# Masked softmax attention on one core: later first tiles, a spread split of V, earlier bounds, and nine of twelve tiles of three row blocks through the crossbar

## The chip, the cores and the metric

One core of one Trainium2 chip. The metric is the device time of one launch in microseconds (us). Before the change it is 937.62 us, the median of 3 runs (933.77 to 938.78).

## What is computed

```python
h = jnp.maximum(_layernorm(x, axis=-1), 0.0)                    # x: 6144 x 128, f32
anchor_adj = jnp.einsum('md,de,ne->mn', h, weight, input)       # input (V): 6144 x 128
scores = jnp.where(adj > 0, anchor_adj, NEG_PAD)                # adj: 6144 x 6144, int32, 0.26% ones
atten = jax.nn.softmax(scores / TEMPERATURE, axis=1)
x = x + atten @ input
```

## The kernel before

**Tiling.** The 6144 rows are 48 row blocks r of 128 rows, two of which make a pair j. The 6144 columns are 6 units u of 1024 columns; a unit has two tiles a = 0, 1 of 512 columns. So a row block has 12 tiles. All float32 products are made of float16 halves: a value is split into a high half and the remainder.

**Steps.** After a preparation the engines run programs that are written out by hand against a common counter G, the step; a row block has 12 steps, and step G computes the scores of row block G // 12, columns 512 (G % 12) onward. Each engine executes its own list strictly in order. The steps order the lists; they are no clock, and an engine can be some steps ahead of another as far as the semaphores let it. Row block 0's scores (steps 0 to 11) are made inside the preparation. Constants are first steps of a stage relative to 12 r: `EXP` 12, `SPLIT` 13, `TURN` 16, `PV_PE` 19, `PV_DMA` 27.

For one tile or unit the stages are:

- SP (SyncE) loads a row block of adj, 3 MB, into one of three slots (`load_adj`, L320 to 329), once the masks of the row block that had the slot are used up.
- VectorE (DVE) turns adj into a mask in place (`make_mask`, L800), each even step.
- TensorE (PE) makes the scores of a step with three matmuls (`scores`, L503 to 505). Two PSUM buffers of a unit each alternate; a buffer is free when `add_mask` has read it.
- DVE adds the mask, writes `probs` (12 slots of a unit) and takes the maximum (`add_mask`, L826), each odd step; after the sixth unit `row_max` gives the exponent's bias.
- ScalarE (ACT) takes the exponent (`exponent`, L649), one unit each even step from step 12 r + 12.
- The probabilities must then be transposed. `crosses(r, u, a)` (L99) chooses the way of a tile:
  - The PE way: PE transposes (`turn_tile`, L515, step 12 r + 16 + 2 u + a), ACT casts the high half (`split_hi`, L631), DVE makes the remainder (`split_lo`, L847), three steps later PE multiplies with V (`multiply_tile`, L540 and L542, eight matmuls).
  - The crossbar way: ACT casts the high half (`plane_hi`, L641, step 12 r + 13 + 2 u), GpSimd (POOL) makes the remainder (`plane_lo`, L434), SP issues a transposing DMA (`turn_planes`, L336), and 14 or 15 steps after the split PE multiplies (step 12 r + 27 + 2 u + a).
  - Before the change the crossbar takes a == 1 of each unit, and both tiles of u == 2 in odd row blocks: 6 and 7 tiles by turns.

**Rings.** Crossbar tiles are numbered d in order. `plane_hi(d)` waits until tile d - 6 has landed (`PLANE_RING` 6, L638); `turn_planes(d)` waits until PE has multiplied tile d - 9 (`TURNED_RING` 9, L335). SP issues loads of adj, loads of x, crossbar transposes and stores of the result from one list, in its order; at a step the load of adj stands ahead of the transposes.

**Orders within a step.** ACT: `split_hi`, `exponent`, `split_v`, `plane_hi`, `scale_h`. DVE: `make_mask`, `split_lo`, `v_last`, `add_mask`, `row_max`, `finish`. So a `plane_hi` that waits for a landing holds up the `split_hi` of later steps on ACT, and a `split_lo` that waits for `split_hi` holds up the masks on DVE.

**The preparation.** For each unit of V: DVE takes its largest magnitude (`unit_of_v_max`), PE adds these over the partitions (`add_v_magnitudes`, L561), DVE makes scales from the bound (`scale_u`, L762 to 770), PE transposes V and multiplies it with the weight, ACT and POOL split the product. After the last unit `scale_v` (five dependent small instructions, L783 to 788) gives V's own scale. V's split into halves happens later, at the steps of `SPLIT_V`: for a unit below `V_BY_POOL` ACT makes two passes (L683, L685) and POOL four instructions (`v_remainder`, L426); for the others ACT makes one pass (L687) and DVE the remainder (`v_last`, L854) one step later. The slot of adj in which V stands is free for the load of row block 4 after that.

The rings and waits around the change, in the kernel's words:

```python
act.wait_ge(planes_turned[e % TURNED_RING], 16 * (e // TURNED_RING + 1))     # L638, e = d - PLANE_RING
sp.wait_ge(pv_done, place[dma_tiles[d - TURNED_RING]] + 1)                   # L335
if G == (HALF * (adj_before[r] + 1) + 1 if adj_before[r] is not None else STEPS + 3):   # L356
```

Of the kernel before, what the change touches and what calls it, by code (L numbers as in the profile page):

```python
# [38 lines left out]
def gnn_attention(nc, x, adj, inp, weight, out):  # L39
# [33 lines left out]
    SPLIT_V = {HALF: 0, HALF + 1: 1, HALF + 3: 2, HALF + 7: 3, HALF + 9: 4, HALF + 11: 5}  # L73
    V_BY_POOL = 3
# [9 lines left out]
    assert FINISH - 2 * STEPS < Q_TURN < Q_SCALE < PV_PE  # L84
# [8 lines left out]
    def pair_at(G, first):  # L93

        j, odd = divmod(G - first, STEPS)
        if odd == 0 and 0 <= j < PAIRS:
            yield j

    def crosses(r, u, a):  # L99

        if r == RB - 1:
            return a == 1 and u < UNITS - 2
        return a == 1 or (r % 2 == 1 and u == 2)

# [7 lines left out]
    order = sorted((HALF * r + (PV_DMA if crosses(r, u, a) else PV_PE) + PER_UNIT * u + a, r, u, a)  # L112
                   for r, u, a in tiles)
# [6 lines left out]
    for G in range(1, STEPS * PAIRS, 2):  # L120
        for due, s, owner in [e for e in busy if e[0] <= G]:
            busy.remove((due, s, owner))
            free.append((s, owner))
        r, u = G // HALF, (G % HALF) // 2
        slot[r, u], old[r, u] = free.pop(0)
        busy.append((HALF * r + TURN + PER_UNIT * (u + 1), slot[r, u], (r, u)))
# [7 lines left out]
    with ExitStack() as ctx:  # L134
# [146 lines left out]
        def tile_of(r, u, a):  # L281
            return probs[:, slot[r, u], a * TILE:(a + 1) * TILE].rearrange("p (c k) -> p c k", c=CH_TILE)
# [12 lines left out]
        def _(sp):  # L295
# [57 lines left out]
            for G in range(END):  # L353
                j, g = divmod(G, STEPS)
                for r in range(2, RB):
                    if G == (HALF * (adj_before[r] + 1) + 1 if adj_before[r] is not None else STEPS + 3):  # L356
                        load_adj(r)
                for a in range(PER_UNIT):
                    for r, u in at(G, SPLIT, PER_UNIT, UNITS):
                        if crosses(r, u, a):  # L360
                            turn_planes(r, u, a)
# [3 lines left out]
                for jj in pair_at(G, FINISH + 1):  # L365
                    store_out(jj)
# [3 lines left out]
        def _(pool):  # L370
# [71 lines left out]
            for G in range(HALF, END):  # L442
                j, g = divmod(G, STEPS)
                if SPLIT_V.get(G, UNITS) < V_BY_POOL:
                    v_remainder(SPLIT_V[G])
                for a in range(PER_UNIT):
                    for r, u in at(G, SPLIT, PER_UNIT, UNITS):
                        if crosses(r, u, a):
                            plane_lo(r, u, a)
                if j >= 1 and g == NORMALISE and j < PAIRS - 1:  # L450
                    normalise(j + 1)
                if g == Q_SCALE + 1 and j < PAIRS - 1:
                    split_h(j + 1)

        @block.tensor
        def _(pe):
# [26 lines left out]
            def scores(r, k):  # L483
# [69 lines left out]
            def add_v_magnitudes(u):  # L553
                pe.wait_ge(v_max_done, u + 1)
                if u == 1:
                    pe.wait_ge(wt_copied, 1)
                if u == 2:
                    pe.wait_ge(h_scaled, 2)
                if u >= 3:
                    pe.wait_ge(masked_done, u - 2)  # L560
                nc.tensor.matmul(ps_bound(u), ones[:], magnitude[:, u:u + 1], start=True, stop=True  # L561
                                 ).then_inc(v_bound_ready, 1)
# [18 lines left out]
            for u in range(UNITS):  # L581
                project_v(2 * u)
                if u >= 1:
                    add_v_magnitudes(u)
                for h in (2 * u, 2 * u + 1):
                    if h > 2 * u:
                        project_v(h)
                    if h + 2 < HALF:
                        transpose_v(h + 2)
                    if h >= 2:  # L590
                        scores(0, h - 2)
            scores(0, HALF - 2)
            scores(0, HALF - 1)
            for G in range(HALF, END):
# [3 lines left out]
                for a in range(PER_UNIT):  # L598
                    for r, u in at(G, TURN + a, PER_UNIT, UNITS):
                        if not crosses(r, u, a):  # L600
                            turn_tile(r, u, a)
                for a in range(PER_UNIT):
                    for r, u in at(G, PV_DMA + a, PER_UNIT, UNITS):
                        if crosses(r, u, a):
                            multiply_tile(r, u, a)
                for a in range(PER_UNIT):
                    for r, u in at(G, PV_PE + a, PER_UNIT, UNITS):
                        if not crosses(r, u, a):
                            multiply_tile(r, u, a)
# [4 lines left out]
        def _(act):  # L614
# [82 lines left out]
            for G in range(HALF, END):  # L697
                j, g = divmod(G, STEPS)
                for a in range(PER_UNIT):
                    for r, u in at(G, TURN + a, PER_UNIT, UNITS):  # L700
                        if not crosses(r, u, a):
                            split_hi(r, u, a)
# [4 lines left out]
                for a in range(PER_UNIT):  # L707
                    for r, u in at(G, SPLIT, PER_UNIT, UNITS):
                        if crosses(r, u, a):
                            plane_hi(r, u, a)  # L710
# [4 lines left out]
        def _(dve):  # L715
# [178 lines left out]
            unit_of_v_max(1)  # L894
            for u in range(1, UNITS):
                scale_u(u)
                if u + 1 < UNITS:
                    unit_of_v_max(u + 1)
# [3 lines left out]
                if u == UNITS - 1:  # L902
# [3 lines left out]
                    scale_v()  # L906
# [4 lines left out]
            for G in range(HALF, END):  # L911
# [7 lines left out]
                for a in range(PER_UNIT):  # L919
                    for r, u in at(G, TURN + a, PER_UNIT, UNITS):  # L920
                        if not crosses(r, u, a):
                            split_lo(r, u, a)
# [6 lines left out]
                for jj in pair_at(G, FINISH):  # L929
                    finish(jj)  # L930
# [19 lines left out]
```

## Time and profile before

| | us |
|---|---|
| median of 3 runs (lowest, highest) | 937.62 (933.77, 938.78) |
| the profiled execution, its own time | 932.22 |
| its span in the trace | 930.4 |
| PE busy | 903.6 (97%) |
| DVE busy | 869.5 (93%) |
| ACT busy | 711.5 (76%) |
| POOL busy | 518.7 (56%) |

The profile has the busy time of each engine, the groups of instructions with the mean duration of one, the idle time before them and what ended it, and for DMAs the time from issue to landing. Records of neighbouring instructions overlap by some hundredths to some tenths of a microsecond, so what an instruction costs its engine is best read as the distance of two starts. TensorE's granted clock is given as a share of 2.4 GHz. The profiled execution is 5.4 us below the median of the runs shown.

### The profile page before, as it was taken

What the parts mean: (1) busy time and instruction counts of PE and PEld (TensorE: products, weight loads), DVE (VectorE), ACT (ScalarE), POOL (GpSimd) and SP (SyncE); (2) the same over time, 40 slices, a digit from 0 to 9 for tenths busy, and PEclk for the clock granted to TensorE, in tenths of its full rate; (3) what the DMA queues carried; (4) which work ended last, traced back from release to release, by engine and by line L of the source; (5) the groups of instructions that cost most, each with busy time, mean ns of one, the idle gap of its engine ahead of it and who ended that gap; (6) DMA issues with size and microseconds to landing.
All of it is one profiled execution on the core that took longest, in us unless ns stands there. A gap on an engine that the chain in (4) does not pass through costs nothing. (4 is left out here: it accounts for less than half of the span.)

```text
span 930.4 us, 20986 instructions
## 1 busy us (share of the span) xinstructions
PE 903.6 (97%) x7539; PEld 666.2 (72%) x7539; DVE 869.5 (93%) x1613; ACT 711.5 (76%) x1245; POOL 518.7 (56%) x563
## 2 busy tenths in 40 slices
PE   7769999999999999999999999999999999999997
PEld 4346767777777777777777777777777777777776
DVE  5888988999999999999999999999999999999994
ACT  5687776877787787777777877877877778778775
POOL 4576646466375465574664664755645646646431
PEclk9989999999999999999999999999999999999999
DMA  9569999999999999999999999999999999999853
GB/s 312 227 163 301 299 270 255 273 289 266 262 278 305 261 260 316 253 270 256 295 268 251 305 286 260 262 307 249 262 295 288 262 265 294 268 257 283 206 95 68
DMA packets 344888, 242.88 MB, mean 261 GB/s; under 512 B 327761, under 2 KB 337233, under 8 KB 338769
## 3 DMA queue, kind: packets, MB, share of 16 engines
q1 hardware_dynamic: 344784, 241.55, 101.3%
q8 instruction: 60, 0.98, 0.4%
q14 instruction: 44, 0.35, 0.1%
HBM read 157.35 MB, written 3.15 MB: 172 GB/s over the span
## 5 line engine op out<-in xcount | busy, mean ns | idle before, releaser
L434 POOL TENSOR_TENSOR planes<-probs,planes 128x512 f16<-128x512 f32 x309 | 379.9, 1238 | 361.4 <-ACT planes L641 361.4
L826 DVE CUSTOM_DVE_ANT_0 probs<-ps_scores,adj_in,s_unscale 128x1024 f32<-128x1024 f32 x288 | 366.1, 1271 | 6.6 <-PE ps_scores L505 2.7
L649 ACT ACTIVATE probs<-probs,exp_bias 128x1024 f32<-128x1024 f32 x288 | 331.7, 1152 | 10.0 <-DVE exp_bias L841 10.0
L807 DVE TENSOR_SCALAR adj_in<-adj_in 128x1024 f32<-128x1024 int32 x288 | 285.5, 991 | 0.0
L631 ACT CAST pt_hi<-ps_pt 128x512 f16<-128x512 f32 x267 | 155.9, 584 | 152.0 <-PE ps_pt L515 151.6
L540 PE MATMUL ps_out<-v_pair,planes_t 128*128 128x256 f16 x1236 | 237.1, 273 | 0.0
L503 PE MATMUL ps_scores<-ut_hi,h_hi 128*128 128x512 f16 x576 | 219.0, 380 | 9.9 <-DVE unit_max L826 8.1
L542 PE MATMUL ps_out<-v_pair,planes_t 128*128 128x128 f16 x1236 | 220.6, 219 | 0.0
L504 PE MATMUL ps_scores<-ut_lo,h_hi 128*128 128x512 f16 x576 | 218.8, 380 | 0.0
L505 PE MATMUL ps_scores<-ut_hi,h_lo 128*128 128x512 f16 x576 | 218.7, 380 | 0.0
L641 ACT CAST planes<-probs 128x512 f16<-128x512 f32 x309 | 188.7, 618 | 36.0 <-DMA planes_t<-planes 27.7
L540 PE MATMUL ps_out<-v_pair,pt_hi 128*128 128x256 f16 x1068 | 205.5, 273 | 5.4 <-DVE pt_lo L847 5.2
L847 DVE TENSOR_TENSOR pt_lo<-ps_pt,pt_hi 128x512 f16<-128x512 f32 x267 | 181.5, 680 | 30.0 <-ACT pt_hi L631 29.9
L542 PE MATMUL ps_out<-v_pair,pt_lo 128*128 128x128 f16 x1068 | 191.1, 219 | 0.0
L515 PEld LDWEIGHTS ps_pt<-ident,probs 128*128 128x128 f32 x1068 | 132.9, 141 | 53.6 <-ACT probs L649 3.3
L515 PE MATMUL ps_pt<-ident,probs 128*128 128x128 f32 x1068 | 160.8, 273 | 3.1 <-ACT probs L649 2.8
L540 PEld LDWEIGHTS ps_out<-v_pair,pt_hi 128*128 128x128 f16 x1068 | 104.7, 98 | 45.8 <-DVE pt_lo L847 5.3
L540 PEld LDWEIGHTS ps_out<-v_pair,planes_t 128*128 128x128 f16 x1236 | 120.9, 98 | 15.9
L542 PEld LDWEIGHTS ps_out<-v_pair,planes_t 128*128 128x128 f16 x1236 | 121.0, 98 | 8.4
L542 PEld LDWEIGHTS ps_out<-v_pair,pt_lo 128*128 128x128 f16 x1068 | 104.7, 98 | 26.7 <-issue 0.2
L505 PEld LDWEIGHTS ps_scores<-ut_hi,h_lo 128*128 128x128 f16 x576 | 56.4, 98 | 68.3 <-issue 0.6
L503 PEld LDWEIGHTS ps_scores<-ut_hi,h_hi 128*128 128x128 f16 x576 | 56.4, 98 | 24.8 <-DVE unit_max L826 12.3
(72 smaller groups left out, 487.7 us busy)
## 6 DMA issues: line engine op xcount, KB each, us to landing
adj_in<-adj SPq DMA_DIRECT2D x47, 3072.0 KB, 11.2
planes_t<-planes SPq DMA_TRANSPOSE x309, 3.8
adj_in<-v SPq DMA_DIRECT2D x6, 512.0 KB, 7.4
adj_in<-adj SPq DMA_DIRECT2D x6, 512.0 KB, 8.2
y<-out_sb SPq DMA_DIRECT2D x24, 128.0 KB, 2.6
x_in<-x SPq DMA_DIRECT2D x5, 512.0 KB, 4.0
x_in<-x SPq DMA_DIRECT2D x1, 384.0 KB, 7.7
x_in<-x SPq DMA_DIRECT2D x1, 128.0 KB, 2.3
```

Source lines behind the costliest of these rows:

```text
L434: nc.gpsimd.tensor_tensor(planes[:, s, 1], tile_of(r, u, a), planes[:, s, 0], ALU.subtract).then_inc(plane_lo_done, 1)
L503: nc.tensor.matmul(dst, h_hi[:, j % 2, rows_of], ut_hi[:, cols], start=True, stop=False)
L504: nc.tensor.matmul(dst, h_hi[:, j % 2, rows_of], ut_lo[:, cols], start=False, stop=False)
L505: last = nc.tensor.matmul(dst, h_lo[:, j % 2, rows_of], ut_hi[:, cols], start=False, stop=True)
L515: last = nc.tensor.transpose(ps_pt[:, t % 2, c, :], tile_of(r, u, a)[:, c, :], ident[:])
L540: nc.tensor.matmul(acc, high[:, s, c, :], v_pair[:, ch].rearrange("p h d -> p (h d)"), start=(p == first_of[j] and c == 0), stop=False)
L542: last = nc.tensor.matmul(acc[:, :D], low[:, s, c, :], v_pair[:, ch, 0, :], start=False, stop=(p == last_of[j] and c == CH_TILE - 1))
L641: nc.scalar.copy(planes[:, d % PLANE_RING, 0], tile_of(r, u, a)).then_inc(plane_hi_done, 1)
L649: nc.scalar.activation(piece, piece, ACT.Exp, bias=exp_bias[:, r % 2:r % 2 + 1], scale=1.0, accum_out=unit_sum[:, r // 2 % 2, r % 2, u:u + ...
L807: nc.vector.tensor_scalar(part.bitcast(F32), part, 0.0, MASKED, ALU.is_le, ALU.mult).then_inc(mask_ready, 1)
L826: nc.vector.tensor_tensor_reduce(out=probs[:, slot[r, u], :], in0=ps_scores[:, n % 2, :], in1=adj_in[:, adj_slot[r], u, :].bitcast(F32), s ...
L847: nc.vector.tensor_tensor(pt_lo[:, t % PT_RING], ps_pt[:, t % 2], pt_hi[:, t % PT_RING], ALU.subtract).then_inc(pt_lo_done, 1)
```

## The change

- `LATE = (6, 4, 2)`: splits, turns and multiplies of row blocks 0, 1, 2 come 6, 4 and 2 steps later; the result of pair 0 is finished 4 steps later.
- `crosses`: of row blocks 0 to 2 the crossbar takes a == 1 and both tiles of odd units: 9, 9, 9 instead of 6, 7, 6. In all 317 crossbar tiles instead of 309, and 8 PE turns fewer.
- V's split is at steps 13, 15, 17, 19, 23, 27 instead of 12, 13, 15, 19, 21, 23, and POOL makes 2 of its remainders, DVE 4, instead of 3 and 3.
- The bound of a unit is made one unit sooner, in another PSUM place, and `scale_v` comes ahead of the last masks of row block 0.
- The load of row block 4 stands at step 30 instead of 27.
- `plane_lo` is two instructions of half the columns instead of one, for all 317 tiles.
- Within a step PE's multiplies are in the order of r, u, a; the crossbar tiles of the last row block (4 tiles) are multiplied from step 12 r + 21 on instead of 12 r + 27.

```diff
-    SPLIT_V = {HALF: 0, HALF + 1: 1, HALF + 3: 2, HALF + 7: 3, HALF + 9: 4, HALF + 11: 5}
-    V_BY_POOL = 3
+    SPLIT_V = {HALF + 1: 0, HALF + 3: 1, HALF + 5: 2, HALF + 7: 3, HALF + 11: 4, HALF + 15: 5}
+    V_BY_POOL = 2
+    LATE = (6, 4, 2)
...
     def crosses(r, u, a):
 
         if r == RB - 1:
             return a == 1 and u < UNITS - 2
+        if r < len(LATE):
+            return a == 1 or u % 2 == 1
         return a == 1 or (r % 2 == 1 and u == 2)
 
+    def late(r):
+
+        return LATE[r] if r < len(LATE) else 0
+
+    def split_step(r, u, a):
+        return HALF * r + SPLIT + late(r) + PER_UNIT * u
+
+    def turn_step(r, u, a):
+        return HALF * r + TURN + late(r) + PER_UNIT * u + a
+
+    def multiply_step(r, u, a):
+        lag = PV_PE + 2 if r == RB - 1 else PV_DMA
+        return HALF * r + (lag if crosses(r, u, a) else PV_PE) + late(r) + PER_UNIT * u + a
+
+    def finish_step(j):
+        return STEPS * j + FINISH + late(2 * j + 1)
...
-            return ps_scores[:, 0, BANK:BANK + 1] if u == 0 else ps_scores[:, (u - 1) % 2, :1]
+            return ps_scores[:, u % 2, BANK:BANK + 1]
...
-                    if G == (HALF * (adj_before[r] + 1) + 1 if adj_before[r] is not None else STEPS + 3):
+                    if G == (HALF * (adj_before[r] + 1) + 1 if adj_before[r] is not None else STEPS + 6):
                         load_adj(r)
...
-                nc.gpsimd.tensor_tensor(planes[:, s, 1], tile_of(r, u, a), planes[:, s, 0], ALU.subtract
-                                        ).then_inc(plane_lo_done, 1)
+                for c in range(0, CH_TILE, 2):
+                    last = nc.gpsimd.tensor_tensor(planes[:, s, 1, c:c + 2], tile_of(r, u, a)[:, c:c + 2],
+                                                   planes[:, s, 0, c:c + 2], ALU.subtract)
+                last.then_inc(plane_lo_done, 1)
...
-                if k % 2 == 0 and unit + 1 < UNITS:
-                    pe.wait_ge(scale_step, W_STEPS + U_STEPS * (unit + 1) + 2)
-                if unit == 0 and k == 1:
-                    pe.wait_ge(scale_step, W_STEPS + 2)
-                if unit == 1 and k == 3:
-                    pe.wait_ge(scale_step, W_STEPS)
+                if k % 2 == 1 and unit + 2 < UNITS:
+                    pe.wait_ge(scale_step, W_STEPS + U_STEPS * (unit + 2) + 2)
...
                 project_v(2 * u)
-                if u >= 1:
-                    add_v_magnitudes(u)
+                if 1 <= u < UNITS - 1:
+                    add_v_magnitudes(u + 1)
...
             scale_u(0)
             unit_of_v_max(1)
+            scale_u(1)
+            unit_of_v_max(2)
             for u in range(1, UNITS):
-                scale_u(u)
                 if u + 1 < UNITS:
-                    unit_of_v_max(u + 1)
+                    scale_u(u + 1)
+                else:
+                    scale_v()
+                if u + 2 < UNITS:
+                    unit_of_v_max(u + 2)
                 make_mask(u - 1)
...
                     for h in range(U_BY_POOL, HALF):
                         ut_last(h)
-                    scale_v()
                 add_mask(0, u - 1)
```

## Rows read from the trace of the kernel before

**Rows 1.** The page, busy time, share and instructions of TensorE.

```profile
PE 903.6 (97%) x7539; PEld 666.2 (72%) x7539; DVE 869.5 (93%) x1613; ACT 711.5 (76%) x1245; POOL 518.7 (56%) x563
```

**Rows 2.** Windows: start:end, length, granted clock, DMA share, GB/s.

```profile
50.00:60.00 10.00, 0.70 0.54 105
...
100.00:110.00 10.00, 1.00 1.12 172
```

**Rows 3.** Timeline around steps 34 and 36: start, duration, engine, line, operation.

```profile
77.62 0.39 PE L503 MATMUL ps_scores<-ut_hi,h_hi 128*128 128x512 f16 x1
...
80.03 0.38 PE L503 MATMUL ps_scores<-ut_hi,h_hi 128*128 128x512 f16 x1
...
80.67 0.60 PE L515 MATMUL ps_pt<-ident,probs 128*128 128x128 f32 x4
...
81.11 0.27 PE L540 MATMUL ps_out<-v_pair,planes_t 128*128 128x256 f16 x1
...
81.77 0.39 PE L466 MATMUL ps_out<-ident,h_norm 128*128 128x128 f32 x2
```

**Rows 4.** Timeline of the preparation, two periods of it and the start of scale_v.

```profile
23.17 0.38 PE L503 MATMUL ps_scores<-ut_hi,h_hi 128*128 128x512 f16 x1 [0.20 <-DVE v_bound L764]
...
27.59 0.38 PE L503 MATMUL ps_scores<-ut_hi,h_hi 128*128 128x512 f16 x1 [0.20 <-DVE v_bound L764]
...
35.10 0.15 DVE L783 TENSOR_REDUCE v_most<-v_bound 128x1 f32<-128x6 f32 x1
```

**Rows 5.** Timeline of ACT: the first exponent and a pass over V.

```profile
39.85 1.15 ACT L649 ACTIVATE probs<-probs,exp_bias 128x1024 f32<-128x1024 f32 x1 [5.45 <-DVE exp_bias L841]
...
41.00 1.13 ACT L683 ACTIVATE adj_in<-adj_in,v_scale 128x1024 f32<-128x1024 f32 x1
```

**Rows 6.** Timeline of DVE: two masked units in sequence, and one remainder of V.

```profile
40.56 1.28 DVE L826 CUSTOM_DVE_ANT_0 probs<-ps_scores,adj_in,s_unscale 128x1024 f32<-128x1024 f32 x1
...
42.60 1.28 DVE L826 CUSTOM_DVE_ANT_0 probs<-ps_scores,adj_in,s_unscale 128x1024 f32<-128x1024 f32 x1
...
56.82 1.57 DVE L854 SCALAR_TENSOR_TENSOR v_pair<-adj_in,v_scale,v_pair 128x1024 f16<-128x1024 f32 x1
```

**Rows 7.** Groups by line and form: busy, mean ns | idle before, releaser.

```profile
L434 POOL TENSOR_TENSOR planes<-probs,planes 128x512 f16<-128x512 f32 x309 | 379.9, 1238 | 361.4 <-ACT planes L641 361.4
...
L807 DVE TENSOR_SCALAR adj_in<-adj_in 128x1024 f32<-128x1024 int32 x288 | 285.5, 991 | 0.0
...
L417 POOL TENSOR_TENSOR ut_lo<-planes,ut_hi 128x256 f16<-128x256 f32 x20 | 13.8, 710 | 8.2 <-ACT planes L672 7.7
```

**Rows 8.** The adj load issued at 91.1 us, from issue to landing.

```profile
DMA to landing us min/median/max: 11.6/11.6/11.6
```

**Rows 9.** Crossbar transposes issued just behind that load.

```profile
L336 SPq DMA_TRANSPOSE planes_t<-planes x2: 1300/5278/9256, 91.8 to 93.2; - x2
...
DMA to landing us min/median/max: 11.4/11.6/11.9
```

**Rows 10.** Crossbar transposes issued from 57.3 to 60.1 us, no load in flight.

```profile
L336 SPq DMA_TRANSPOSE planes_t<-planes x2: 1236/1276/1316, 57.3 to 60.1; - x2
...
DMA to landing us min/median/max: 3.1/3.1/3.2
```

**Rows 11.** Timeline from 122 us: a landing, and who waits behind it.

```profile
122.59 0.62 ACT L641 CAST planes<-probs 128x512 f16<-128x512 f32 x1 [4.68 <-DMA planes_t<-planes]
...
123.72 0.69 DVE L847 TENSOR_TENSOR pt_lo<-ps_pt,pt_hi 128x512 f16<-128x512 f32 x1 [3.71 <-ACT pt_hi L631]
...
124.47 0.28 PE L540 MATMUL ps_out<-v_pair,pt_hi 128*128 128x256 f16 x1 [1.35 <-DVE pt_lo L847]
```

**Rows 12.** Window of steps 34 to 64: length, PE, PEld, DVE, ACT, POOL busy, clock, DMA.

```profile
77.60:125.70 48.10, 45.87 (x384) 33.41 (x384) 41.61 (x79) 33.20 (x60) 24.37 (x26) 1.00 1.09 282
```

**Rows 13.** Waits from 908 to 921 us: us in total, times, longest.

```profile
PE ps_out L540 <- DVE pt_lo L847: 1.0, 3, 0.3
```

**Rows 14.** Waits of the whole span for a crossbar landing: us in total, times, longest.

```profile
ACT planes L641 <- DMA planes_t<-planes: 27.7, 20, 4.7
```

More of the change, by code:

```diff
@@ L91, in at @@
                 yield r, k
[L93 to L97, printed above, removed]
     def crosses(r, u, a):
@@ L102, in crosses, with tiles_at @@
             return a == 1 and u < UNITS - 2
+        if r < len(LATE):
+            return a == 1 or u % 2 == 1
         return a == 1 or (r % 2 == 1 and u == 2)
+    def late(r):
[9 more added lines that the diff above has]
+        return STEPS * j + FINISH + late(2 * j + 1)
+    def tiles_at(G, step):
+        for r in range(max(0, G // HALF - 5), min(RB, G // HALF + 1)):
+            for u in range(UNITS):
+                for a in range(PER_UNIT):
+                    if step(r, u, a) == G:
+                        yield r, u, a
     tiles = [(r, u, a) for r in range(RB) for u in range(UNITS) for a in range(PER_UNIT)]
@@ L111, in gnn_attention @@
     dma_tile = {k: d for d, k in enumerate(dma_tiles)}
-    order = sorted((HALF * r + (PV_DMA if crosses(r, u, a) else PV_PE) + PER_UNIT * u + a, r, u, a)
-                   for r, u, a in tiles)
+    order = sorted((multiply_step(*k), *k) for k in tiles)
     place = {(r, u, a): p for p, (_, r, u, a) in enumerate(order)}
@@ L125, in gnn_attention @@
         slot[r, u], old[r, u] = free.pop(0)
-        busy.append((HALF * r + TURN + PER_UNIT * (u + 1), slot[r, u], (r, u)))
+        busy.append((HALF * r + TURN + late(r) + PER_UNIT * (u + 1), slot[r, u], (r, u)))
     adj_slot = {r: r % V_ADJ if r < 4 else (r + 1) % ADJ_RING for r in range(RB)}
@@ L364, in _ @@
                     load_x(t)
-                for jj in pair_at(G, FINISH + 1):
-                    store_out(jj)
+                for jj in range(PAIRS):
+                    if G == finish_step(jj) + 1:
+                        store_out(jj)
             sp.wait_ge(out_stored, 16 * PAIRS)
@@ L445, in _ @@
                     v_remainder(SPLIT_V[G])
[L446 to L449, printed above, removed]
+                for r, u, a in tiles_at(G, split_step):
+                    if crosses(r, u, a):
+                        plane_lo(r, u, a)
                 if j >= 1 and g == NORMALISE and j < PAIRS - 1:
@@ L597, in _ @@
                     scores(G // HALF, G % HALF)
[L598 to L609, printed above, removed]
+                for r, u, a in tiles_at(G, turn_step):
+                    if not crosses(r, u, a):
+                        turn_tile(r, u, a)
+                for r, u, a in tiles_at(G, multiply_step):
+                    multiply_tile(r, u, a)
                 if g == Q_TURN and j + 1 < PAIRS:
@@ L698, in _ @@
                 j, g = divmod(G, STEPS)
[L699 to L702, printed above, removed]
+                for r, u, a in tiles_at(G, turn_step):
+                    if not crosses(r, u, a):
+                        split_hi(r, u, a)
                 for r, u in at(G, EXP, PER_UNIT, UNITS):
@@ L706, in _ @@
                     split_v(SPLIT_V[G])
[L707 to L710, printed above, removed]
+                for r, u, a in tiles_at(G, split_step):
+                    if crosses(r, u, a):
+                        plane_hi(r, u, a)
                 if g == Q_SCALE and j + 1 < PAIRS:
@@ L918, in _ @@
                     row_moments(j + 1)
[L919 to L922, printed above, removed]
+                for r, u, a in tiles_at(G, turn_step):
+                    if not crosses(r, u, a):
+                        split_lo(r, u, a)
                 if SPLIT_V.get(G - 1, 0) >= V_BY_POOL:
@@ L928, in _ @@
                         row_max(G // HALF)
-                for jj in pair_at(G, FINISH):
-                    finish(jj)
+                for jj in range(PAIRS):
+                    if G == finish_step(jj):
+                        finish(jj)
                 for r, _ in at(G, INVERT, 1, 1):
```

21 lines of the change are left out of this document (11 added, 10 removed).

## The prediction

> **What bounds the kernel now.** I read the page first: PE is busy 97% of the span, so the end is PE's work plus its idle time [rows 1]. The timeline prices that work: from a start of scores to the turn behind it 0.65 us, a turned tile 0.44, a multiplied tile 0.66 (81.11 to 81.77) [rows 3]. A row block is 12 x 0.65 + 12 x 0.66 + 5.5 x 0.44 + 0.1 = 18.3 us, which is its pace from 180 us on, where PE shows no gap. So all that can be won lies in the 8 turns that go and in the idle time before 180 us and in the last 20 us. The windows by DMA then show a second queue that is nearly full: the DMA engines' share is 0.54 at 50 to 60 us but 1.12 at 100 to 110 and 1.09 over steps 34 to 64 [rows 2, 12]. Last, the single DMAs: a load of adj lands 11.6 us after its issue [rows 8]; two transposes issued behind it land 11.4 to 11.9 us after theirs, so they wait for the load, and the second issue holds SP for 9.3 us [rows 9]; with no load in flight a transpose lands in 3.1 us and the next can go 1.3 us later [rows 10]. What a late landing does is there already once: ACT's `plane_hi` waits 4.68 us, DVE's `split_lo` behind it 3.71, PE 1.35 [rows 11].
>
> **The parts, on the profiled execution's own time (932.22 us, 5.4 below the median of 937.62).**
>
> *Preparation.* A unit's period is 27.59 - 23.17 = 4.42 us [rows 4]. PE's work in it is 2 x 0.65 of scores, 2 x 0.86 of projection, 2 x 0.44 of transposes and 0.15 of bound, about 4.1; the rest is the wait for the bound, which now is there a unit sooner. Five periods give 1.6 us (between 0 and 1.6). `scale_v`, five dependent instructions at 0.15 to 0.2 [rows 4], stood between the last `ut_last` and the masks; it now runs while DVE would wait for PE: 1.0 us (0 to 1). So the first exponent, at 39.85 now [rows 5], comes at about 37.2.
>
> *Steps 12 to 34, the later tiles and V.* PE has little but scores here, so the lists of ACT and DVE set the time. ACT after the first exponent up to V's third unit: three exponents at 1.15 [rows 5], two units of V in two passes of about 1.06, `scale_h` 0.54, one pass 1.04: 9.2 us, ending at 46.4. DVE waits there about 2.4 us for it (its `v_last(2)`), and then has its own list: ten units at 42.60 - 40.56 = 2.04 [rows 6], four remainders of V at 1.27 to 1.57 [rows 6], three `split_lo` at 0.6, 0.35 for the maximum, and some 2.4 for masks that stand behind POOL. That is 32.5 us after 37.1, the start of step 12's mask: score step 34 at about 70.0, now 77.62 [rows 3], 7.6 us sooner. But at that step 8 multiplies and 4 turns fewer are done than now (8 x 0.66 + 4 x 0.44 = 7.0 us of PE); of these, 8 turns in all never come (3.5 us), so 3.5 us have to be made good. V's third unit moved from POOL to DVE is in these sums: ACT saves 1.1 us, POOL 4 x 0.7, DVE pays 1.3.
>
> *PE's idle time from step 34 to 64.* The window of these steps has 48.10 - 45.87 = 2.2 us without any record [rows 12], about 3.0 with the matmul tails that cover each gap. If nothing new is late, these go too, since DVE has fewer `split_lo`. Sum so far: -7.6 + 3.5 - 3.0 = -7.1 us.
>
> *The split `plane_lo`.* Two halves at 0.71 instead of one at 1.24 [rows 7]: 0.18 us more per tile on POOL, which idles 361 us ahead of these. Its cover is the queue on SP; without it each tile lands 0.18 later. DVE's mask, 0.99 in the mean [rows 7] and some 0.7 where POOL stands still, waits for POOL's instruction to end, and will wait for half of one. DVE is not the bound later on: 0 us (0 to -2).
>
> *The tail.* PE waits 1.0 us for `split_lo` in three places near the end [rows 13], and the last row block's crossbar tiles, multiplied 6 steps sooner, can fill these: -0.7 (0 to -1.6). Without new waits the change would be worth -7.8 us.
>
> *More tiles through the crossbar.* Here is the cost. 27 tiles instead of 19 in three row blocks, 9 in every 10 steps. I follow SP's list. Tile 9 (row block 1, u 0) waits at L335 for the multiply of tile 0, step 34, so it is issued at 72.0 (POOL's remainder is done by 71.5). Behind it stands the load of row block 4: issued 73.4, landed 84.3 (10.9 after its issue, some 0.7 less than the row, whose load had a slower transpose ahead of it [rows 8]). Tiles 10 and 11 land 1 and 2 us later, 12, 13, 14 are issued from 84.3 on at 1.3 us each, then the load of row block 5: issued 88.3, landed 99.2, and tile 15 behind it at 100.1. Now ACT: `plane_hi` of tile 21, step 43, waits for tile 15 (L638). It starts at 100.1; then 0.5, an exponent 1.15, two `plane_hi` 1.0 (the second waits 0.1 for its landing), `split_hi(2, 2, 0)` of step 46 0.5; DVE's `split_lo` 0.7: PE's multiply of step 49 starts at 104.0. PE's own work from step 34 to there is 16 scores, 17 multiplies, 4 turns and a turn of h: 10.4 + 11.2 + 1.8 + 0.3 = 23.7 us, so 93.7. **Lost: 10.3 us.** The same happens once more: the load of row block 6 goes out after tile 24 and a load of x, at 112.0, lands at 124.0, tile 25 at 124.9; ACT's step 55 waits for it, `split_hi` of step 58 ends 2.7 us later, and the multiply of step 61 starts at 128.3, where PE's work alone (19.6 us from 104.0) has it at 123.6. **Lost: 4.7 us.** The bounds of the two: 0 (if PE's pace leaves tiles more room) and 16 + 7 (if each load takes 2 us more and POOL is late as well). I take the values as followed, since the chain of [rows 11] shows each link at the present rate.
>
> By the Trainium skill (DMA: Bandwidth & Descriptors, Latency and other measured facts) a DMA transpose moves 261 GB/s in the worse case, which is 1.0 us for the 256 KB of a tile. The row has 1.3 us from issue to issue [rows 10]; five of them lie in the chain from tile 9 to 15 and some in the second, so by the page the losses would be 2 us smaller. The row is of these very tiles, and decides.
>
> **Sum.** -7.8 + 10.3 + 4.7 = +7.2 us: 939.4 for an execution like the profiled one, 937.6 + 7.2 = 944.8 for the median.
>
> **Rivals.**
>
> 1. *The queue has the room (faster).* Tiles wait 14 steps between split and multiply, and 8 more transposes are 8 x 1.3 = 11 us in a queue whose share was 0.54 at 50 to 60 us [rows 2]. If tiles 10 to 15 reach ACT in time, both losses vanish: 937.6 - 7.8 = 929.8. For it: nothing waits on the crossbar for long today. Against: the share 1.12 later on [rows 2], and the loads of row blocks 4 and 5, with only five tiles between, that use 22 of the 28 us from tile 9's landing to tile 15's. It decides as soon as the losses are below 7.8 us.
> 2. *Half of it.* Only one of the losses is there, or each is half: 7.5 of 15 us, so gain and loss cancel: 937.3. This is also the time if the change does nothing. For it: ACT may be ahead of its steps by more than I gave it.
> 3. *The clock.* From 37 to 58 us PE has fewer than 11 us of work in 21. In the trace of before the clock is at its half level (1.2 GHz) for part of 50 to 60 us, mean 0.70 [rows 2], after PE had stood idle twice for some 3 us, and rose again after dense work. If the lower level holds over most of steps 12 to 25, a pair of score steps takes 2.6 us instead of 1.3, over DVE's 2.04, and ten units lose 0.3 to 0.5 each: 3 us more, 947.8. The Trainium skill (TensorE: Matmul & The Clock Gate, What's actually happening) has the slow clock as the default, which activity releases; that speaks for this rival and against setting tiles back.
>
> **How the numbers follow.** Forecast 0.45 (own range 940 to 952), rival 1 0.29, rival 2 0.16, rival 3 0.10. 0.5% is 4.7 us, about what a measurement of this kernel can tell from no change. Faster by more (below 932.9): rival 1, less its part between 932.9 and 934, 0.28. Within: rival 2 and the forecast's lower edge, 0.22. Slower (over 942.3): forecast and rival 3, 0.50. The range reaches from rival 1's time, 929.5, to 952, which takes in the upper bound of the losses but not all of rival 3.
>
> **What would show it.** Right: in the waits ACT's line 641 behind "DMA planes_t" grows from 27.7 us [rows 14], with single waits of 7 to 10 us between 78 and 125 us; DVE's `split_lo` waits behind ACT and PE's multiply behind DVE; PE idles about 10 us around 94 to 104 and 4 around 124 to 128; the first exponent is near 37.2, step 34's score near 70. Wrong: PE without gaps from 75 us on, transposes of tiles 10 to 15 landing within 3 to 5 us; or the load of row block 4 issued much before 73; or a PE clock of 0.5 over 10 us and more. The tail is right if the three waits near the end are gone.

## The result, and the profile after

The changed kernel takes 946.44 us (median of 4, 946.13 to 947.0) beside 937.12 us for the one before (median of 4): 1.0107 times as long, 95% interval 1.0078 to 1.0136, 9.3 us at the medians. Its profiled execution has a span of 945.2 us; the profiled one of before was among the fastest of its kernel, so the two traces lie 14.8 us apart, more than the medians do. All stretches below are read from these two traces.

The page after, the engines' line and the groups that answer to [rows 1] and [rows 7]:

```profile
PE 907.5 (96%) x7507; PEld 667.0 (71%) x7507; DVE 857.4 (91%) x1606; ACT 710.7 (75%) x1244; POOL 624.8 (66%) x884
...
L457 POOL TENSOR_TENSOR planes<-probs,planes 128x256 f16<-128x256 f32 x634 | 497.4, 811 | 272.2 <-ACT planes L655 271.9
...
L819 DVE TENSOR_SCALAR adj_in<-adj_in 128x1024 f32<-128x1024 int32 x288 | 262.4, 911 | 0.2
```

PE has 32 matmuls fewer (8 turned tiles) and yet 4 us more of busy time: part of its work ran at the lower clock. POOL is busy 106 us longer; some 99 of them are the price of the halves, since e2 below, with the same tiles and whole instructions, has 526.2. DVE's mask is shorter, 911 ns for 991. Neither moves the time, as e2 shows.

The start, from the timeline (the first exponent, step 34's scores):

```profile
38.97 1.15 ACT L663 ACTIVATE probs<-probs,exp_bias 128x1024 f32<-128x1024 f32 x1 [4.93 <-DVE exp_bias L853]
...
71.94 0.38 PE L522 MATMUL ps_scores<-ut_hi,h_hi 128*128 128x512 f16 x1
```

Both are sooner than before (39.85 [rows 5], 77.62 [rows 3]). The waits from 70 to 143 us, in total, times, longest:

```profile
ACT planes L655 <- DMA planes_t<-planes: 31.6, 8, 10.3
DVE pt_lo L859 <- ACT pt_hi L645: 27.9, 5, 7.8
...
PE ps_out L559 <- DVE pt_lo L859: 10.4, 3, 5.1
...
PE ps_pt L534 <- ACT probs L663: 4.9, 1, 4.9
```

More than half of all of ACT's waiting for landings (53.3 us in the span, 27.7 before [rows 14]) lies in these 73 us, and the longest single one is 10.3 us where it was 4.7. PE's three long waits are 5.1 us (ended at 93.6), 4.2 (at 109.4) and 4.9 (at 134.4). The links of the second in the timeline, to be read downward:

```profile
105.35 0.62 ACT L655 CAST planes<-probs 128x512 f16<-128x512 f32 x1 [8.68 <-DMA planes_t<-planes]
...
108.67 0.69 DVE L859 TENSOR_TENSOR pt_lo<-ps_pt,pt_hi 128x512 f16<-128x512 f32 x1 [7.81 <-ACT pt_hi L645]
...
109.42 0.39 PE L559 MATMUL ps_out<-v_pair,pt_hi 128*128 128x256 f16 x1 [4.16 <-DVE pt_lo L859]
```

It is the chain of [rows 11] with larger numbers. The landing that ACT waits for is that of tile 15, issued right behind the load of row block 5. The answers for single issues show it; in each, the first line has the issues, their durations in ns and when they started, and the last the time from issue to landing. In order: the transposes of tiles 10 and 11, just behind the load of row block 4, and who waited for them; the load of row block 5; the transposes of tiles 15 and 16 behind that load, tile 15 with the 12.2 us, so landed at 105.3.

```profile
L357 SPq DMA_TRANSPOSE planes_t<-planes x2: 1242/5210/9178, 77.5 to 79.0; - x2
...
  ACT planes L655: 6.7, 2
...
DMA to landing us min/median/max: 11.2/11.4/11.7
...
L348 SPq DMA_DIRECT2D adj_in<-adj x1: 573/573/573, 92.4 to 92.4; - x1
...
DMA to landing us min/median/max: 11.9/11.9/11.9
...
L357 SPq DMA_TRANSPOSE planes_t<-planes x2: 4864/5472/6080, 93.1 to 98.0; - x2
...
  ACT planes L655: 8.7, 1
...
DMA to landing us min/median/max: 8.2/10.2/12.2
```

The load of row block 6, issued at 118.8, took 12.9 us, and tile 25 behind it landed at 132.5; ACT's cast that waited for it (10.3 us) starts at 132.6. PE's first long wait comes the same way from tile 10, which landed at 89.2: ACT's cast behind it, after 6.3 us of waiting, starts at 89.3.

And the windows (start:end, length, busy PE, PEld, DVE, ACT, POOL, then the granted clock, the DMA share, GB/s):

```profile
50.00:60.00 10.00, 8.22 (x34) 3.88 (x34) 9.93 (x17) 7.98 (x14) 7.00 (x8) 0.67 0.45 87
60.00:70.00 10.00, 7.17 (x27) 3.74 (x28) 9.93 (x19) 8.31 (x15) 8.15 (x13) 0.67 1.00 341
90.00:97.00 7.00, 3.36 (x16) 2.08 (x17) 4.11 (x6) 5.53 (x10) 6.22 (x10) 0.55 1.03 269
...
107.00:115.00 8.00, 5.58 (x27) 3.71 (x28) 6.15 (x17) 7.31 (x15) 6.84 (x10) 0.57 0.85 160
131.00:139.00 8.00, 4.62 (x25) 3.36 (x26) 3.44 (x7) 6.31 (x11) 4.28 (x6) 0.57 0.97 195
```

In the last three the DMA share is 0.85 to 1.03; in 90 to 97 us, while it is full, PE works 3.4 us of 7. In each of these three, which lie around PE's long waits, the clock is at its lower level for most of the window.

### The profile page after: what moved, and what is told of

Read it like the earlier page. It is cut to its first block, busy times and chain, and to the rows that moved or that the text cites. A ratio compares the mean times of both kernels' runs of the same rounds, so it can differ in the third digit from the quotient of the medians.

```text
span 945.2 us, 21236 instructions
## 1 busy us (share of the span) xinstructions
PE 907.5 (96%) x7507; PEld 667.0 (71%) x7507; DVE 857.4 (91%) x1606; ACT 710.7 (75%) x1244; POOL 624.8 (66%) x884
## 4 chain that ended last, share of the span: by engine, by line
PE 83%; DMA 4%; POOL 2%; ACT 2%; DVE 2%; issue 2%; SPq 0%; DVEq 0%; ACTq 0%; POOLq 0%
PE ps_out L559 24%; PE ps_out L561 12%; PE ps_scores L522 12%; PE ps_scores L523 11%; PE ps_scores L524 11%; PE ps_pt L534 11%; DMA planes_t<-planes 4%; POOL planes L457 2%; DVE probs L838 1%; ACT probs L663 1%; PE ps_out L489 0%; ACT planes L655 0%; DVE adj_in L819 0%; ACT pt_hi L645 0%; SPq L357 0%
## 5 line engine op out<-in xcount | busy, mean ns | idle before, releaser
L457 POOL TENSOR_TENSOR planes<-probs,planes 128x256 f16<-128x256 f32 x634 | 497.4, 811 | 272.2 <-ACT planes L655 271.9
L819 DVE TENSOR_SCALAR adj_in<-adj_in 128x1024 f32<-128x1024 int32 x288 | 262.4, 911 | 0.2
L645 ACT CAST pt_hi<-ps_pt 128x512 f16<-128x512 f32 x259 | 151.5, 585 | 147.3 <-PE ps_pt L534 146.0
L559 PE MATMUL ps_out<-v_pair,planes_t 128*128 128x256 f16 x1268 | 244.5, 274 | 0.0
L655 ACT CAST planes<-probs 128x512 f16<-128x512 f32 x317 | 193.0, 617 | 61.2 <-DMA planes_t<-planes 53.3
L522 PE MATMUL ps_scores<-ut_hi,h_hi 128*128 128x512 f16 x576 | 220.9, 383 | 10.3 <-DVE unit_max L838 9.4
L859 DVE TENSOR_TENSOR pt_lo<-ps_pt,pt_hi 128x512 f16<-128x512 f32 x259 | 176.9, 683 | 55.9 <-ACT pt_hi L645 55.4
L561 PE MATMUL ps_out<-v_pair,planes_t 128*128 128x128 f16 x1268 | 227.6, 220 | 0.0
L559 PE MATMUL ps_out<-v_pair,pt_hi 128*128 128x256 f16 x1036 | 200.4, 274 | 11.7 <-DVE pt_lo L859 11.6
L561 PE MATMUL ps_out<-v_pair,pt_lo 128*128 128x128 f16 x1036 | 186.4, 220 | 0.0
L559 PEld LDWEIGHTS ps_out<-v_pair,planes_t 128*128 128x128 f16 x1268 | 124.8, 98 | 18.2 <-issue 0.3
L559 PEld LDWEIGHTS ps_out<-v_pair,pt_hi 128*128 128x128 f16 x1036 | 101.9, 98 | 48.9 <-DVE pt_lo L859 12.2
L561 PEld LDWEIGHTS ps_out<-v_pair,planes_t 128*128 128x128 f16 x1268 | 124.7, 98 | 9.9 <-issue 0.3
```

The costliest lines, as they stand in the source:

```text
L457: last = nc.gpsimd.tensor_tensor(planes[:, s, 1, c:c + 2], tile_of(r, u, a)[:, c:c + 2], planes[:, s, 0, c:c + 2], ALU.subtract)
L522: nc.tensor.matmul(dst, h_hi[:, j % 2, rows_of], ut_hi[:, cols], start=True, stop=False)
L559: nc.tensor.matmul(acc, high[:, s, c, :], v_pair[:, ch].rearrange("p h d -> p (h d)"), start=(p == first_of[j] and c == 0), stop=False)
L561: last = nc.tensor.matmul(acc[:, :D], low[:, s, c, :], v_pair[:, ch, 0, :], start=False, stop=(p == last_of[j] and c == CH_TILE - 1))
L655: nc.scalar.copy(planes[:, d % PLANE_RING, 0], tile_of(r, u, a)).then_inc(plane_hi_done, 1)
L819: nc.vector.tensor_scalar(part.bitcast(F32), part, 0.0, MASKED, ALU.is_le, ALU.mult).then_inc(mask_ready, 1)
```

## The experiments

The theory: the time is lost because ACT, which holds the lists of exponents and of the PE way, waits for crossbar landings behind loads of adj. The rivals: POOL's two halves, the clock in the emptier early steps, and the setting back itself. All ratios are to the kernel before on the same chip; in brackets is the 95% interval. The first four shared one set of its runs (median 938.77 us), e8, e9, e10 and e6 another (935.97), the last four a third (939.01).

**e1_six: the old division.**

```diff
-        if r < len(LATE):
-            return a == 1 or u % 2 == 1
```

> The changed kernel with the tiles of row blocks 0 to 2 divided as before (6, 7, 6 through the crossbar); all else of the change stays. Crossbar theory (the eight extra tiles make ACT wait for landings): ACT's waits for crossbar landings fall from 53 us to 25 to 35, the three PE waits of 4 to 5 us between 90 and 135 us go, and the kernel is 3 to 8 us faster than before: 929 to 934. Split theory (POOL's two halves, 811 ns each, cost the time): no change against the changed kernel, 946. Clock theory (the emptier early steps cost it): 942 to 946, with half-clock stretches as now.

Measured: 0.9972 (0.9947 to 0.9998), 937.19 us beside 938.77. The rest of the change is worth 2.6 us (between 0.2 and 5.0), less than the 3 to 8 that I expected; the division alone costs 1.35% or 12.7 us, give or take some 3.5. The split of POOL and the early steps are unchanged here, so neither is the cause of these. The other parts (V's split, the bounds, the order at the end) were not tried one by one; only their sum is known. But ACT's total wait did not fall, it rose, and of the long PE waits, which I expected to go, one of 4.5 us is there. The waits of the whole span:

```profile
ACT planes L653 <- DMA planes_t<-planes: 73.4, 36, 5.7
DVE pt_lo L857 <- ACT pt_hi L643: 57.9, 44, 5.5
...
PE ps_pt L532 <- DVE pt_lo L857: 4.5, 1, 4.5
```

36 waits of 2 us in the mean, at most 5.7. Of the 73.4 us, 63.1 lie after 130 us, in waits of at most 3.7 us, and hardly anything of them reaches PE, whose waits for `split_lo` ahead of a multiply sum up to 1.2 us over the span: the three steps between a turn and its multiply cover them. The one of 5.7 us, ended by a landing at 86 us, does reach PE, with 4.5. My expectation had the wrong quantity: the total of ACT's waits does not tell the time. The table behind e14 shows that the longest alone does not either.

**e2_whole: POOL's remainder in one instruction.**

```diff
-                for c in range(0, CH_TILE, 2):
-                    last = nc.gpsimd.tensor_tensor(planes[:, s, 1, c:c + 2], tile_of(r, u, a)[:, c:c + 2],
-                                                   planes[:, s, 0, c:c + 2], ALU.subtract)
+                last = nc.gpsimd.tensor_tensor(planes[:, s, 1], tile_of(r, u, a), planes[:, s, 0], ALU.subtract)
```

> The changed kernel with the crossbar remainder on POOL in one instruction, not two halves. Crossbar theory: within 2 us of the changed kernel, 944 to 948, since SP's queue holds each tile longer than POOL does; perhaps a little better around step 34, as tile 9 is ready sooner. Split theory: back to 936 to 939.

Measured: 1.0118 (1.0086 to 1.0149), 948.41 us. Not told from the changed kernel's 1.0107; the split theory falls. DVE's mask is back at 1004 ns, also without an effect on the time.

**e4_nine: the kernel before with the new division alone.**

```diff
+        if r < 3:
+            return a == 1 or u % 2 == 1
         return a == 1 or (r % 2 == 1 and u == 2)
```

> The kernel before with only the division of row blocks 0 to 2 changed to nine crossbar tiles each; no later tiles, no other part. Crossbar theory: the splits now come 9 in each 12 steps and not in 10, so each loss is smaller, but two loads of adj stand close together at steps 25 and 27: ACT waits 40 to 50 us for landings, and the kernel is 2 to 10 us slower than before: 939 to 947. Split theory: 933 to 936 (only the turns saved).

Measured: 1.0069 (1.0044 to 1.0095), 945.07 us, 6.5 us slower than before. With no tile set back and whole instructions the nine tiles cost by themselves. From 70 to 150 us PE's `ps_out` waits 6.5 us for DVE, in two waits, the longest 4.8; one of 6.6 us stands ahead of them, between 40 and 70 us.

**e5_late0: the changed kernel with LATE = (0, 0, 0).**

```diff
-    LATE = (6, 4, 2)
+    LATE = (0, 0, 0)
```

> The changed kernel with LATE = (0, 0, 0): nine tiles, spread split of V, earlier bounds and half instructions stay, and no tile is set back. Crossbar theory: nine tiles now come in 12 steps, so losses are some 3 to 5 us smaller than in the changed kernel, but the first tiles meet V's split again: 941 to 946. Clock theory (the setting back is what costs): 934 to 938, with at most one half-clock stretch.

Measured: 1.0061 (1.0039 to 1.0082), 943.82 us. Setting back costs 0.46%, some 4 us (give or take 3), when nine tiles go through the crossbar. A likely reason is that it packs the row blocks' tiles into 10 steps each; no run isolates that. The larger part of the loss stays without it.

**e8_short_loads: the cost taken away.**

```diff
+                if r in (4, 5, 6):
+                    sp.dma_start(adj_in[:, adj_slot[r], 0],
+                                 blocks_of(adj)[r // X_BLOCKS, r % X_BLOCKS, :, :UNIT]
+                                 ).then_inc(adj_loaded[adj_slot[r]], 16)
+                    return
```

> The changed kernel, but the loads of adj for row blocks 4, 5 and 6 bring only their first unit (0.5 of 3 MB each); the masks of their other units are made of what stands in the slots, so these rows' results are others. It takes 27 us of transfers out of the crossbar's queue and leaves every engine its work. Crossbar theory: nine tiles no longer wait behind loads, the PE waits between 90 and 135 us go, ACT's waits for landings fall to 20 to 35 us, and the kernel is 4 to 9 us faster than before: 930 to 935. If the losses come from POOL, the clock or the order of the steps alone: 943 to 947 as the changed kernel.

Measured: 0.9892 (0.9859 to 0.9924), 925.56 us: 10.1 us faster than before, a little more than the 4 to 9 that I expected, and 2.15% or 20 us faster than the changed kernel, with every engine's list the same (PE has 7507 matmuls, DVE 1606 instructions in both). The kernel leaves out five sixths of three loads, so it does not compute the result. Its waits and its window from 75 to 134.5 us:

```profile
DVE pt_lo L864 <- ACT pt_hi L650: 33.4, 37, 2.6
ACT planes L660 <- DMA planes_t<-planes: 25.3, 25, 3.3
```

```profile
75.00:134.50 59.50, 58.76 (x512) 43.84 (x513) 50.93 (x93) 45.43 (x83) 48.74 (x68) 1.00 1.05 218
```

The longest wait for a landing is 3.3 us, PE is busy 58.8 of 59.5 us, and the clock stays at 1.00. The early steps are as empty as in the changed kernel (the clock is 0.71 and 0.83 in 50 to 60 and 60 to 70 us), so the clock there is no large cost. Taking the tiles out (e1) and taking the loads out (e8) both bring PE's waits down: what costs is that the two meet in one queue, and this is shown. Not separated is whether a tile is late because the DMA engines are busy with the load or because SP stands still behind it. The 20 us are more than the 12.7 of the eight tiles; the kernel before has waits behind these loads too [rows 11, 14], and no run took the loads out of it, so how the 20 us divide is open.

**e9_nine_row0: 9, 7, 6.**

```diff
-        if r < len(LATE):
+        if r < 1:
             return a == 1 or u % 2 == 1
```

> The changed kernel with nine crossbar tiles in row block 0 only (9, 7, 6). Crossbar theory: the three extra tiles fall where the queue still has room, so the time is that of 6, 7, 6 with the changed rest, or 1 us less: 934 to 937 beside 938.8 for before. If any extra tile costs: 938 to 941.

Measured: 1.0015 (0.9991 to 1.0038), 937.89 us: 0.43%, about 4 us, more than 6, 7, 6 (e1), where I expected none; beside e10 and e6 of its own set it is 2.6 and 3.2 us more. The three extra tiles fall where the queue is half empty, but the loads of row blocks 4 and 5 come behind them all the same. One PE turn waits 6.0 us, where in e1 it was 4.5.

**e10_666: six tiles in row block 1 too.**

```diff
         if r < len(LATE):
-            return a == 1 or u % 2 == 1
+            return a == 1
```

> The changed kernel with six crossbar tiles in each of row blocks 0 to 2 (6, 6, 6). Crossbar theory: one tile fewer while the loads of row blocks 4 and 5 are in the queue shortens the wait of ACT near 88 us; one PE turn more costs 0.4 us: 933 to 937. If it does not matter: as 6, 7, 6, 936 to 938.

Measured: 0.9997 (0.9979 to 1.0016), 935.28 us. No gain over 6, 7, 6 (e1); the two intervals overlap.

**e6_six_late0: the old division and no setting back.** Both edits, of e1 and of e5.

> The changed kernel with the old division (6, 7, 6) and LATE = (0, 0, 0): spread split of V, earlier bounds, half instructions and the order at the end stay. If setting back the first tiles helps when the crossbar is not overfull, this is 2 to 4 us slower than the same with LATE = (6, 4, 2), 938 to 941; if it does not, the same or faster, 934 to 937.

Measured: 0.999 (0.9969 to 1.0011), 934.73 us beside 935.97. Beside 0.9972 with LATE that is not resolved: with the old division setting back neither helps nor hurts by what can be measured.

**e11_ring5 and e12_ring7: other rings.**

```diff
-PLANE_RING = 6
-TURNED_RING = 9
+PLANE_RING = 5      # e12: 7
+TURNED_RING = 10    # e12: 8
```

> The changed kernel with 5 planes before the crossbar and 10 behind it, not 6 and 9 (the same memory, 15 tiles under way in all). If the link is ACT's wait for the landing of tile d - 6, it now waits for d - 5: tile 15, behind the load of row block 5, holds up tile 20 of step 41 in place of tile 21 of step 43, so each of the PE waits begins some 2 steps sooner and is 2 to 4 us longer: 950 to 958. If only the queue's throughput counts, PE waits for landings and not for ACT, and the time stays 944 to 947 or falls a little, as SP waits less for PE.

Measured: 1.0184 (1.0146 to 1.0222), 956.72 us, 0.77% or 7 us longer than the changed kernel, clear of both intervals. ACT's waits for landings over the span are now

```profile
ACT planes L655 <- DMA planes_t<-planes: 113.8, 41, 8.9
DVE pt_lo L859 <- ACT pt_hi L645: 78.9, 43, 9.2
PE ps_out L559 <- DVE pt_lo L859: 21.3, 8, 5.8
```

One plane less makes it worse, as the link through ACT's wait has it (950 to 958) and the queue's throughput alone does not (944 to 947). ACT's longest wait is shorter than the changed kernel's 10.3 us, but PE has eight of these waits with 21.3 us in all, where it had five with 11.6. My expectation had SP waiting less for PE behind the deeper second ring; the trace has it waiting more, 9.3 us where the changed kernel has 3.4. As both rings were changed at once, that part is not told from ACT's.

> The changed kernel with 7 planes before the crossbar and 8 behind it. Link through ACT: each wait begins up to 2 steps later and is 1 to 3 us shorter, though SP now waits for the multiply of tile d - 8, one or two steps later than for d - 9, and the load of row block 4 behind it with it: 940 to 946. Throughput alone: 945 to 950, since SP waits longer.

Measured: 1.0088 (1.0057 to 1.0119), 948.16 us. In the direction expected of the link, but within the interval of the changed kernel: it decides nothing, and that a deeper ring would help is not shown.

**e13_spread and e14_six_spread: the loads later in the list.** The loads of row blocks 4, 5 and 6 stand at steps 33, 41, 51 instead of 30, 37, 49. All three come later, but only the first two stand further apart, by one step; the second and third are two steps closer.

```diff
-                    if G == (HALF * (adj_before[r] + 1) + 1 if adj_before[r] is not None else STEPS + 6):
+                    if G == {4: 33, 5: 41, 6: 51}.get(r, HALF * ((adj_before[r] or 0) + 1) + 1):
```

> The changed kernel with the loads of row blocks 4, 5, 6 at steps 33, 41, 51 instead of 30, 37, 49. Crossbar theory: the queue has the same amount to do, so at most one of the three losses gets smaller: 941 to 947. If the nearness of the loads is what costs and not the amount, 932 to 938.

Measured: 1.0125 (1.0077 to 1.0172), 951.97 us (944.13 to 956.36, the widest scatter of all): no gain. In the trace steps 34 to 64 take 67.8 us, 3.0 less than in the changed kernel, and that is lost again later. Since the edit brought two of the loads closer, it does not tell the amount in the queue from the nearness of the loads.

> The changed kernel with six, seven, six crossbar tiles and the loads of row blocks 4, 5, 6 at steps 33, 41, 51. There is one loss of some 5 us left in that kernel, near 95 us, behind the load of row block 5. If spreading the loads gives the tiles room, it goes: 2 to 5 us faster than with the old places, a ratio of 0.992 to 0.996 to before. If not: 0.996 to 1.000.

Measured: 1.0004 (0.9983 to 1.0025), 938.75 us. The longest ACT wait from 70 to 150 us is 4.7 us and no PE wait there exceeds 1.4, but the whole is no faster than with the old places. The traces show where it went: steps 34 to 64 take 50.8 us where e1 takes 55.2, but steps 64 to 90 take 46.6 where e1 takes 40.1. From 123 to 170 us ACT has three waits for landings with 12.5 us, the longest 5.3, and PE waits 3.4 us; e1 has one of 2.1 and none on PE. The collision moved to later loads.

No version that computes the result beats the kernel before by more than e1's 0.3%. The runs together, one trace each (the last column is 180 us less PE's busy time in the first 180 us):

| | time beside before | ACT's waits for landings, us | longest, us | PE idle in the first 180 us |
|---|---|---|---|---|
| e8, short loads | 0.9892 | 25.3 | 3.3 | 19.7 |
| e1, old division | 0.9972 | 73.4 | 5.7 | 22.5 |
| e6, old division, LATE 0 | 0.999 | 62.4 | 5.8 | 22.6 |
| e10, six tiles each | 0.9997 | 53.9 | 7.9 | 21.5 |
| before | 1 | 27.7 | 4.7 | 21.8 |
| e14, old division, loads later | 1.0004 | 55.6 | 5.3 | 22.2 |
| e9, nine in row block 0 | 1.0015 | 57.3 | 6.7 | 24.1 |
| e5, LATE 0 | 1.0061 | 63.4 | 8.0 | 29.7 |
| e4, new division alone | 1.0069 | 52.3 | 7.9 | 29.5 |
| e12, 7 planes | 1.0088 | 71.3 | 9.0 | 30.5 |
| the changed kernel | 1.0107 | 53.3 | 10.3 | 33.4 |
| e2, POOL whole | 1.0118 | 49.8 | 9.6 | 33.7 |
| e13, loads later | 1.0125 | 82.7 | 8.7 | 34.6 |
| e11, 5 planes | 1.0184 | 113.8 | 8.9 | 37.4 |

The total of ACT's waits does not order the runs, and the longest does so only roughly; PE's idle time does, to within about 1 us.

## Why the prediction was right, point by point

**The sum.** +7.2 us were forecast (944.8), +9.3 measured at the medians (946.44). By the ratios of the runs it splits into the division of the tiles, 12.7 us (e1 beside the changed kernel; forecast 15.0 - 3.5 for the turns saved = 11.5), and the rest, -2.6 us (forecast -7.8 + 3.5 = -4.3). Both parts have the right sign and about the right size.

The closeness of the total is in part luck. The prediction worked on the profiled execution's own time, and between the two profiled executions the distance is twice its sum. By the starts of the scores in both traces:

| stretch | forecast, us | the two traces, us |
|---|---|---|
| up to the scores of step 34 | -7.6 | -5.7 |
| steps 34 to 64 | 3.5 - 3.0 + 15.0 = +15.5 | 70.8 - 48.1 = +22.7 |
| step 64 to the last scores | 0 | -1.0 |
| from there to the end | -0.7 | -1.3 |
| all | +7.2 | +14.8 |

In steps 34 to 64 PE has 15.6 us without a record beside 2.2 before, 13.4 more (the forecast has 15.0 - 3.0 = 12.0), and 3.5 us of work to make good. The other 5.8 us have no term in the prediction; most likely they are PE's work at the lower clock behind its own waits, which the windows put at 6.8 us at most (last section). That the medians lie only 9.3 us apart comes from the trace of before, 5.4 us under its kernel's median; where its other executions lose that time no trace here shows. The stated range, 929.5 to 952, holds the times of the first two rivals too, so that the result lies in it says less than the chain below.

**More tiles through the crossbar.** The chain came link by link, each some microseconds late:

| | forecast, us | measured, us |
|---|---|---|
| first exponent | 37.2 | 39.0 |
| scores of step 34 | 70.0 | 71.9 |
| tile 9 issued | 72.0 | 75.5 |
| load of row block 4 issued, landed | 73.4, 84.3 | 76.9, 88.3 |
| load of row block 5 issued, landed | 88.3, 99.2 | 92.4, 104.3 |
| ACT's cast of tile 21 starts | 100.1 | 105.35 |
| multiply of step 49 | 104.0 | 109.4 |
| load of row block 6 landed | 124.0 | 131.7 |
| PE waits, first chain | 10.3 | 5.1 + 4.2 |
| PE wait, second chain | 4.7 | 4.9 |

Step 34 was 1.9 us late. At tile 9 it is 3.5: the load of row block 3, issued at 59.7 and landed at 70.4, held up tiles 4 and 5 (tile 4 landed 9.7 us after its issue), and SP was still sending tiles 6 to 8 when tile 9 was due. The prediction does not follow that load. It also let tiles 10 and 11 pass without a wait; the first of PE's three waits, 5.1 us, is behind tile 10, and only the sum of the first chain is as forecast. In the second chain PE waited for an exponent (`ps_pt` behind `probs`), not for `split_lo`; the exponent stands behind the same `plane_hi` on ACT.

Two slips of the working change nothing: the 28 us of the first rival run from tile 9's issue (72.0) to tile 15's landing (100.1), from its landing it is 25; and that rival's time is 929.8 where it is worked out and 929.5 in the range.

**Rule and row.** 1.3 us from issue to issue of a transpose held (tiles 12, 13 and 14 go 1.36 us apart, which is 193 GB/s for the 256 KB of one), so the Trainium skill's 261 GB/s (DMA: Bandwidth & Descriptors, Latency and other measured facts) is not reached here.

**The preparation.** The first exponent came 0.9 us sooner, not 2.6. The part that was worked out held: from the first scores to the first exponent it is 22.95 us beside 25.53 before, 2.6 less, and the period of a unit fell from 4.42 us to 28.19 - 24.13 = 4.06. What was missed stands ahead of it. The first scores come at 16.0 us, before at 14.3. PE's second `add_v_magnitudes` now waits in its list for a maximum of DVE that is not made yet, ahead of the first scores:

```profile
15.30 0.38 PE L580 MATMUL ps_scores<-magnitude,ones 128*128 128x1 f32 x2 [1.04 <-DVE magnitude L765]
...
16.02 0.38 PE L522 MATMUL ps_scores<-ut_hi,h_hi 128*128 128x512 f16 x1
```

That wait is not the whole of it: e1 has the same preparation and 0.9 us of the same wait, but first scores at 14.5 and the first exponent at 37.5, 2.4 us sooner than before, nearly as forecast. Over the twelve traces with this preparation the first scores lie between 14.5 and 16.2 us. So the 0.9 us of this execution are one draw of a spread; where it comes from is open.

**Steps 12 to 34.** DVE waited 2.37 us for ACT's pass over V's third unit, 2.4 forecast, and step 34 came 33.0 us after the first exponent, 32.8 forecast. It was 5.7 us sooner than before, not 7.6, nearly all for the late start.

**The tail.** PE's waits for `split_lo` near the end fell from 1.0 us in three to 0.3 in one [rows 13], and from the last scores to the end it takes 1.3 us less, 0.7 forecast (0 to 1.6).

**The rivals.** That the queue has the room fell with the result, and e8 shows about what it would have given: when the loads make room the time is 10.1 us below before, and the span of its trace 923.8 us beside 930.4, 6.6 below, around the -7.8 of that rival. The clock as a cost of the emptier steps fell as well, though its sign came: with 0.67 from 50 to 70 us PE was at the lower level for some 13 us, more than the 10 that were to speak for it. It cost next to nothing, since DVE's list sets the time there: from step 12 to step 34 it took 35.4 us, and 35.1 in e1, where the clock in 50 to 70 us is 0.91. It came in at another place, below.

**The halves of `plane_lo`** cost and gain nothing that can be measured (e2), though DVE's mask did get 0.08 us shorter.

## What to carry to other kernels

Before work is moved to a queue that looks half empty, list what stands in that queue in its order with landing times from the trace, and follow each late landing through the engines' lists to the engine that sets the end. The mean share of the queue and the total of a wait tell little: many short waits can be covered by the slack behind them (e1), and a few long ones are not. What has to be added up is the idle time that reaches the bounding engine. The ring in front of a shared queue decides how soon its writer waits for a late landing: 5 planes were worse than 6, 7 not measurably better. Where memory allows no more, do not send more through the queue in the stretch where long transfers come together, and look at where a moved collision goes (e14). A wait that is moved sooner in an in-order list must be checked against what now stands behind it.

## What the hardware showed that was not expected

- Each of PE's three waits of 4 to 5 us in the changed kernel had the lower clock behind it: the windows 90 to 97, 107 to 115 and 131 to 139 us have mean clocks of 0.55, 0.57 and 0.57, so the level was 0.5 for 6.3, 6.9 and 6.9 us of them (twice the missing share times the length). PE was busy 3.36, 5.58 and 4.62 us in these windows, so at most half of that, 6.8 us in all, is lost on top of the waits. In e1 the wait of 4.5 us had 3.4 us of the lower level behind it (84 to 101 us has a mean of 0.90). In e8, without the waits, the clock is 1.00 throughout 75 to 134.5 us. A wait's price should be given with this, but with care: of the changed kernel's four executions one had a mean clock of 0.991 over the span and took 946.13 us, the profiled one 0.981 and 947.0.
- SP itself stands still behind a load: with a 3 MB load and two transposes under way the second transpose's issue takes 9.3 us [rows 9], and 9.2 us in the changed kernel, so everything later in SP's list waits too.
- The DMA share does not tell a queue that makes others wait from one that does not: from 75 to 134.5 us it is 1.00 in the changed kernel, with PE busy 44.2 of 59.5 us, and 1.05 in e8, with 58.8.
- POOL's half instruction takes 811 ns in the mean where its row of before for that size had 710 [rows 7]: two halves cost 1.62 us for the 1.24 of one.
